# A selective-scan block: x turned by VectorE in 32 by 32 blocks instead of by TensorE

### What does this kernel compute?

```python
# x (4, 1024, 512) float32; DI = 1024 channels, 16 states
xr, gate = split(x @ W_in.T)                       # (4, 1024, 1024) each
xr = xr + t_emb[:, None, :]
xc = silu(causal_depthwise_conv4(xr) + b_conv)
xn = layernorm(xc) * ln_g + ln_b
Bm, Cm, dt = split(xn @ W_xproj.T, 3)              # 16 states each
dt = tanh(dt @ W_dt.T + b_dt) * 0.01
Ad = 1 + dt * (-tanh(A_log))
Bd = Bm * minimum(norm(xn), 1)
for t in range(1024):                              # the scan
    h = clip(h * Ad[t] + Bd[t] * xn[t], -10, 10)
    y[t] = sum_over_states(Cm[t] * h)
out = x + ((y + D * xn) * silu(gate)) @ W_out.T
```

### What does the change do?

The load of x is split in four, one for each 32 partitions, and its access pattern puts the pieces in an order (runs of 32 elements, 128 bytes) in which four 32 by 32 block transposes on VectorE give x_t directly. TensorE's x_transpose and ScalarE's x_out are removed, with their places in the order of PSUM bank a. VectorE does one transpose (128x128) after w of steps 0, 1, 2 and 3 of chunks 0 to 28, and those of the first three chunks before the scan. The first one in a chunk waits for the load and for the last gate product of the chunk before, which still reads the x_t buffer.

```diff
@@ sync
-            sp.dma_start(x_in[:, :], x[:, 0:T, :]).then_inc(x_loaded, DMA)
+            def x_groups(at):
+
+                src = x[:, at, :].rearrange("b t (c a i) -> a t c b i", a=4, c=KC)
+                for a in range(4):
+                    sp.dma_start(x_in[32 * a:32 * a + 32, :].rearrange("p (c b i) -> p c b i", c=KC, b=B), src[a]).then_inc(x_loaded, DMA)
+
+            x_groups(slice(0, T))
...
                 if has(k, -3, NCH - 5):
-                    sp.wait_ge(a_full, turned)
-                    sp.dma_start(x_in[:, :], x[:, bass.ds(at_next, T), :]).then_inc(x_loaded, DMA)
+                    sp.wait_ge(xt_ready, turned)
+                    x_groups(bass.ds(at_next, T))
@@ tensor
-            def x_transpose(k):
-
-                open_a(k, A_XT)
-                if at(k, -3):
-                    pe.wait_ge(vecs_loaded, VECS * DMA)
-                pe.wait_ge(x_loaded, (k + 4) * DMA)
-                for c in range(KC):
-                    mm = pe.transpose(a_bank[:, TOK * c:TOK * c + TOK], x_in[:, P * c:P * c + P], ident_s[:, :])
-                mm.then_inc(a_full, 1)
...
-                    if t == 3 and front1:
-                        x_transpose(k)
@@ scalar
-            def x_out(k, k3):
-
-                act.wait_ge(a_full, job_a(k, A_XT) + 1)
-                act.activation(x_t[k3][:, :, :].rearrange("p a b -> p (a b)"), a_bank[:, :], ACT.Copy).then_inc(xt_ready, 1)
-                act.wait_ge(xt_ready, k + 4)
-                act.sem_inc(a_free, 1)
@@ vector
+            def x_turn(k, c):
+
+                if c == 0:
+                    dve.wait_ge(x_loaded, (k + 4) * (4 * DMA))
+                    if has(k, 0, NCH):
+                        dve.wait_ge(b_full, job_b(k - 1, B_GATE1) + 1)
+                turn = dve.transpose(x_t[k % 3][:, c, :], x_in[:, P * c:P * c + P])
+                if c == KC - 1:
+                    turn.then_inc(xt_ready, 1)
...
                     dve.scalar_tensor_tensor(out=w[:, :], in0=g[:, (t - 1) % RING, :], scalar=par[kp][:, 0, t:t + 1],
                                              in1=xb[t % XB][:, :], op0=ALU.mult, op1=ALU.add).then_inc(x_used, 1)
+                    if t < KC and has(k, 0, NCH - 4):
+                        x_turn(k, t)
                     if has(k, 0, NCH - 3):
                         between(k, kp, (t, 0))
                     dve.wait_ge(x_used, k * T + (t + 1))
                     dve.tensor_scalar(g[:, t % RING, :], w[:, :], LIM, -LIM, ALU.min, ALU.max).then_inc(clipped, 1)
```

More of the change, by code:

```diff
@@ L44 @@
 V_BCONV, V_G, V_B, V_D, V_TEMB, V_ALL = TAPS, TAPS + 1, TAPS + 2, TAPS + 3, TAPS + 4, TAPS + 4 + B
-A_TOK1, A_XT, A_BK0, A_SEL, A_BK1, A_GATE0, A_UT = range(7)
+A_TOK1, A_BK0, A_SEL, A_BK1, A_GATE0, A_UT = range(6)
 B_TOK0, B_XR0, B_XR1, B_GATE1 = range(4)
@@ L53, in job_a @@
     if isinstance(k, int):
-        if k == -3:
-            return 0
         if k == -2:
-            return 4 if place == A_UT else 1 + (A_XT, A_TOK1).index(place)
+            return 2 if place == A_UT else 0
         if k == -1:
-            return 3 if place == A_SEL else 5 + (A_TOK1, A_XT, A_BK0, A_BK1, A_GATE0, A_UT).index(place)
-        if k == NCH - 3:
-            return 7 * k + 11 + (A_TOK1, A_BK0, A_SEL, A_BK1, A_GATE0, A_UT).index(place)
+            return 1 if place == A_SEL else 3 + (A_TOK1, A_BK0, A_BK1, A_GATE0, A_UT).index(place)
         if k == NCH - 2:
-            return 7 * k + 10 + (A_BK0, A_SEL, A_BK1, A_GATE0).index(place)
-    return k * 7 + (11 + place)
+            return 6 * k + 8 + (A_BK0, A_SEL, A_BK1, A_GATE0).index(place)
+    return k * 6 + (8 + place)
 def job_b(k, place):
@@ L382, in one @@
                 np_ = (kp + 1) % 2
-                front1, front2b = has(k, -3, NCH - 4), has(k, -1, NCH - 2)
+                front2b = has(k, -1, NCH - 2)
                 def val(v):
@@ L392, in one @@
                 by_third = [val(k * 3 + (5 + h)) for h in range(2)]
-                turned = val(job_a(k, A_XT) + 1) if front1 else None
+                turned = val(k + 4)
                 at_back, at_prev, at_next = val((k - 2) * T), val((k - 1) * T), val((k + 4) * T)
@@ L584, in chunk_zero @@
             def chunk_zero():
-                x_transpose(-3)
+                pe.wait_ge(vecs_loaded, VECS * DMA)
                 channel_rows()
@@ L596, in chunk_zero @@
                 project_in(y_ps, early_full[1], x_t[0], 1)
-                x_transpose(-2)
                 weight_sums()
@@ L616, in chunk_two @@
                 raw_stats(-1)
-                x_transpose(-1)
                 open_b(-1, B_XR0)
@@ L885, in chunk_zero @@
             def chunk_zero():
-                x_out(-3, 0)
                 channel_rows()
@@ L894, in chunk_zero @@
                 act.wait_ge(taps_free[1], 1)
-                tap_products(-3, 1, y_ps, early_free[1], 0, 2)
-                x_out(-2, 1)
-                tap_products(-3, 1, y_ps, early_free[1], 2, 4)
+                tap_products(-3, 1, y_ps, early_free[1])
                 silu(0, 0, cv)
@@ L924, in chunk_two @@
                 raw_copy(k)
-                x_out(k, 2)
                 deviation(k)
@@ L958, in one @@
                     raw_copy(k)
-                if front1:
-                    x_out(k, k3)
                 if front2a:
@@ L1008, in _ @@
             dve.memset(ones_w[:, :], 1.0).then_inc(consts_set, 1)
+            def x_turn(k, c):
[6 more added lines that the diff above has]
+                    turn.then_inc(xt_ready, 1)
+            for c in range(KC):
+                x_turn(-3, c)
             dve.wait_ge(vecs_loaded, VECS * DMA)
@@ L1118, in one @@
                     if at(k, -3):
+                        for c in range(KC):
+                            x_turn(-2, c)
                         dve.wait_ge(proj_loaded, PROJ * DMA)
@@ L1137, in one @@
                         if at(k, -2):
+                            for c in range(KC):
+                                x_turn(-1, c)
                             dve.wait_ge(w_rows_ready, 1)
```

### What does the profiler show before the change?

How to read it: one execution, slowest core, us unless ns; L and a number is a source line. 1 busy time by engine, 2 the same in 40 slices (tenths; PEclk the granted TensorE clock), 3 DMA queues, 4 the chain that set the end, 5 groups by cost and what they waited for, 6 DMA issues and landing times.

```text
span 1484.0 us, 30338 instructions
## 1 busy us (share of the span) xinstructions
PE 1409.6 (95%) x9696; PEld 861.2 (58%) x9696; DVE 1344.6 (91%) x2540; ACT 957.9 (65%) x2407; POOL 1000.9 (67%) x955
## 2 busy tenths in 40 slices
PE   6679999999999999999999999999999999998884
PEld 6555655566566655656655666665556666654331
DVE  5599999999999999999999999999999999999993
ACT  4776677766667677666767766677776666774100
POOL 2246777777778777777787777777777777775222
PEclk8899999999999999999999999999999999999997
DMA  6333233333323233333323333332333332323300
GB/s 209 66 60 62 57 63 63 81 69 71 80 62 65 63 75 72 68 80 65 66 63 71 75 70 76 71 64 64 66 80 67 73 78 61 64 56 72 73 15 21
DMA packets 155782, 103.07 MB, mean 69 GB/s; under 512 B 74736, under 2 KB 142576, under 8 KB 155520
## 3 DMA queue, kind: packets, MB, share of 16 engines
q1 hardware_dynamic: 155648, 101.34, 31.7%
HBM read 23.71 MB, written 8.39 MB: 22 GB/s over the span
## 4 chain that ended last, share of the span: by engine, by line
PE 85%; DVE 9%; ACT 2%; issue 2%; POOL 1%; DMA 0%; POOLq 0%; SPq 0%; DVEq 0%; ACTq 0%
PE b_bank L444 23%; PE y_ps L480 15%; PE o_ps L503 15%; PE xb L465 12%; PE a_bank L444 8%; DVE w L1169 5%; PE o_ps L517 4%; DVE g L1174 3%; PE a_bank L549 2%; PE o_ps L496 2%; PE b_bank L528 1%; PE a_bank L528 1%; PE a_bank L457 1%; ACT taps L776 1%; PE o_ps L579 0%
## 5 line engine op out<-in xcount | busy, mean ns | idle before, releaser
L1169 DVE SCALAR_TENSOR_TENSOR w<-g,par,xb 128x512 f32<-128x512 f32 x1024 | 764.7, 747 | 54.3 <-PE xb L465 16.4
L1174 DVE TENSOR_SCALAR g<-w 128x512 f32<-128x512 f32 x1024 | 478.0, 467 | 25.8
L444 PEld LDWEIGHTS b_bank<-x_t,w_in_s 128*128 128x128 f32 x2944 | 349.3, 192 | 88.1 <-issue 85.7
L444 PE MATMUL b_bank<-x_t,w_in_s 128*128 128x128 f32 x2944 | 386.2, 281 | 1.7 <-ACT taps L776 0.9
L480 PE MATMUL y_ps<-g,cw 128*32 128x512 f32 x2048 | 276.6, 612 | 3.6 <-DVE g L1174 3.4
L503 PE MATMUL o_ps<-w_out_s,yg 128*128 128x512 f32 x512 | 274.6, 631 | 3.4 <-POOL yg L1214 3.4
L776 ACT ACTIVATE taps<-b_bank,vec_s 128x128 f32<-128x128 f32 x960 | 254.9, 418 | 20.7 <-PE b_bank L444 20.6
L465 PE MATMUL xb<-xs,uw 64*128 64x512 bf16 x1024 | 225.1, 436 | 19.4 <-DVE w L1169 19.3
L465 PEld LDWEIGHTS xb<-xs,uw 64*128 64x128 bf16 x1024 | 73.3, 140 | 178.2 <-issue 80.8
L1205 POOL TENSOR_TENSOR y_sum<-y_sum,d_xn 128x512 f32<-128x512 f32 x64 | 94.3, 1473 | 115.1 <-DVE w L1169 94.0
L444 PEld LDWEIGHTS a_bank<-x_t,w_in_s 128*128 128x128 f32 x1024 | 126.5, 195 | 53.0 <-issue 50.3
(11 more groups left out here) (114 smaller groups left out, 1601.8 us busy)
## 6 DMA issues: line engine op xcount, KB each, us to landing
xs<-parts SPq DMA_DIRECT2D x512, 128.0 KB
x_in<-x_d SPq DMA_DIRECT2D x32, 256.0 KB
uw<-u_turned SPq DMA_DIRECT2D x512, 4.0 KB
x_res<-x_d SPq DMA_DIRECT2D x32, 256.0 KB
out_d<-o_sb SPq DMA_DIRECT2D x32, 256.0 KB
w_in_s<-w_in_d SPq DMA_DIRECT2D x4, 512.0 KB, 7.9
w_in_s<-w_in_d SPq DMA_DIRECT2D x1, 2048.0 KB, 15.6
w_out_s<-w_out_d SPq DMA_DIRECT2D x1, 2048.0 KB, 19.6
```

The source lines that it names most:

```text
L444: mm = pe.matmul(bank[:, TOK * s:TOK * s + TOK], w_in_s[:, c, col0 + chan(jh):col0 + chan(jh) + P], src[:, c, :], start=(c == 0), stop=(c ...
L1169: dve.scalar_tensor_tensor(out=w[:, :], in0=g[:, (t - 1) % RING, :], scalar=par[kp][:, 0, t:t + 1], in1=xb[t % XB][:, :], op0=ALU.mult, op ...
L1174: dve.tensor_scalar(g[:, t % RING, :], w[:, :], LIM, -LIM, ALU.min, ALU.max).then_inc(clipped, 1)
```

### How fast was the old version?

| quantity | value |
|---|---|
| device time, median of 3 runs | 1484.92 us (1484.8 to 1485.35) |
| profiled execution: its own time / its span | 1485.92 us / 1484.0 us |
| TensorE busy | 1409.6 us (95%) |
| VectorE busy | 1344.6 us (91%) |
| ScalarE / GpSimd busy | 957.9 us (65%) / 1000.9 us (67%) |
| chain that ended last, by engine | PE 85%, DVE 9%, ACT 2% |
| q1 (hardware_dynamic) DMA queue | 155648 packets, 101.34 MB, 31.7% |
| SyncE, issue of the first x_in load | 0.75 us |

### What was predicted before the run?

It took VectorE, with 0.4 us of slack a chunk and clips waiting for GpSimd, to bound the changed kernel: 1485 + 67 for the chunks + 2 at the start, about 1554 us, range 1512 to 1580.

### Did it help?

Slower: a run takes 5.6% more time than it did.

| quantity | before | after |
|---|---|---|
| device time, median | 1485.13 us (4 runs, 1484.8 to 1485.6) | 1567.49 us (4 runs, 1566.65 to 1568.73) |
| profiled execution: own time / span | 1485.92 / 1484.0 us | 1568.02 / 1566.2 us |
| w of the first / the last scan step starts at | 87.0 / 1458.0 us | 87.2 / 1539.4 us |
| a chunk in the middle of the scan (w to w, median of chunks 3 to 26) | 43.02 us | 46.11 us |

The ratio is 1.0555, 95% interval [1.0538, 1.0572]. The start is the same within 0.2 us; between the first and the last w of the scan the change adds 81.2 us.

The account below looks back on a forecast made before the run.

Parts of the forecast that it names:

- VectorE has 0.4 us of slack in a chunk: Mid-scan chunk: of the 0.6 us of TensorE transposes leaving, only 0.4 us can be had before VectorE bounds it.
- 0.9 us net for each of the two long ones: Steps 1 and 3: clip behind a transpose waits for GpSimd's y_sum or yg, about 0.9 us lost at each.
- 0.7 us for the shorter one, at step 0: Step 0: transpose ahead of the clip hands the shorter paced GpSimd instruction the lead, about 0.7 us lost.
- 0.1 us for the wait for the gate product: Each chunk: VectorE's wait for the gate product was put at 0.1 us.
- Own time of the transposes: VectorE between w and clip: four transposes at about 0.11 us each, about +0.5 us a chunk.
- 2.3 us a chunk over 29 chunks, 67 us: Scan: all chunk losses less the 0.4 us slack lengthen a chunk by 2.3 us, 67 us over 29 chunks.
- 2 us more at the start for the three more load issues: Kernel start: three more load issues at 0.75 us each add about 2 us.

### Why the prediction held, and which of its terms did not

Main cause. The change makes the kernel 82 us slower (1485.13 to 1567.49 us) because of where VectorE's transposes stand and what they wait for, not because of their own time, 0.07 us each. They stand between w (the first of the two VectorE instructions of a scan step) and the clip (the second) of steps 0 to 3 of each chunk. At steps 1 and 3 GpSimd starts y_sum and yg off the same w, 0.07 to 0.08 us after its end; the clip, 0.03 us after it before the change, now follows after 0.14 or 0.15, so it waits until the GpSimd instruction is through and takes 1.5 us instead of 0.43. These two steps grew by 1.19 and 1.17 us. Summed over the scan, from w to w, steps 1 and 3 add 55.5 us, of which steps 2 and 4 give 6.8 back. With only the order turned round, transpose behind the clip, both steps are back at 1.31 us and the kernel takes 1502.65 us; with only GpSimd's two instructions moved to steps 4 and 5 both are at 1.31 us as well. The second cause is nearly as large, 43.7 us at step 0: the first transpose of a chunk needs the x_t buffer that the gate product of the chunk before still reads, and VectorE stands 1.3 us for it. Step 19, at which VectorE no longer waits for TensorE, gives back 10.7 us. With a fourth buffer and the transposes behind the clip the kernel took 1478.16 us, 7 below the kernel before.

- *VectorE has 0.4 us of slack in a chunk, so TensorE's 0.6 us can't be had in full.* Right. With no transposes in the scan at all a chunk took 42.65 us against 43.02, and the kernel 1474.95 us.
- *At steps with a paced GpSimd instruction the transpose hands GpSimd the lead; 0.9 us net for each of the two long ones.* Right in mechanism, a little short in size: 1.18 each, less 0.11 and 0.19 at the steps behind, which had met the tail of the same GpSimd instruction before. That is 1.03 each. The wait had been read off shift, an instruction of another kind, with two inputs in SBUF. That the clip waits as well could be read off the clip of step 2 in the kernel before, which meets the end of y_sum and takes 0.61 us instead of 0.43:

```profile
735.69 0.61 DVE L1174 TENSOR_SCALAR g<-w 128x512 f32<-128x512 f32 x1
```

- *0.7 us for the shorter one, at step 0.* It did not occur in the changed kernel (the clip of step 0 took 0.39 us), because VectorE stood still there and GpSimd's low part ran in the meantime. With a fourth x_t buffer, which takes the wait away, it did: the clip took 1.05 us and step 0 1.98, 0.73 above before, and the kernel 1541.98 us. The two costs of step 0 hide each other in part.
- *0.1 us for the wait for the gate product.* This is the step that failed. The stall measured 1.27 us, step 0 grew by 1.42, and VectorE idled 39.1 us for it over the kernel. I took it that TensorE, held up less, would run ahead and have the product done. The timeline of TensorE after shows why it doesn't, from the end of one gate product into the next chunk:

```profile
770.98 2.94 PE L446 MATMUL b_bank<-x_t,w_in_s 128*128 128x128 f32 x24
...
779.24 0.44 PE L457 MATMUL xb<-xs,uw 64*128 64x512 bf16 x2 [0.44 <-DVE w L1161]
780.86 1.06 PE L472 MATMUL y_ps<-g,cw 128*32 128x512 f32 x8 [1.18 <-DVE g L1168]
...
789.21 0.43 PE L457 MATMUL xb<-xs,uw 64*128 64x512 bf16 x2 [0.99 <-DVE w L1161]
...
799.38 0.33 PE L531 MATMUL a_bank<-order_s,bcd 128*32 128x32 f32 x16 [0.38 <-ACT d_xn L784]
```

  TensorE gains a lead and has to hand it back: it stands for VectorE's w and its late clip of step 3 (0.44 and 1.18 us), for the w of step 9 (0.99) and for ScalarE's d_xn (0.38), 3.0 us in a chunk that is 3.1 us longer. From step 10 on VectorE runs as fast as before, less the 0.4 us for which it no longer waits at step 19. In the kernel before, the product was done as long after w of step 0, seen in TensorE's row and then VectorE's row of a chunk's start; there nobody on VectorE waited for it:

```profile
774.41 2.94 PE L444 MATMUL b_bank<-x_t,w_in_s 128*128 128x128 f32 x24
```

```profile
775.44 0.75 DVE L1169 SCALAR_TENSOR_TENSOR w<-g,par,xb 128x512 f32<-128x512 f32 x1
```

  The product ends at 777.35, w at 776.19: 1.16 us. In the changed kernel the product ends at 773.92 and w at 772.76: 1.16 us again. That lateness was there to be read, and it came back in full as the stall.

  TensorE's clock is no part of it. In every second one of chunks 4 to 24 of the changed kernel the granted clock fell from 2.4 to 1.2 GHz for 3.4 us behind the wait of 1.18 us (0.50 from 734.70 to 738.10, and 1.00 in the same place a chunk later), and the eight y_ps matmuls took 1.93 us instead of 1.06. Of chunks 6 to 24 those with and without such a stretch take 46.12 and 46.11 us in the mean.

- *Own time of the transposes.* I had counted 0.11 us each. Between w and the clip it is 0.07: with GpSimd's two instructions moved away, steps 1, 2 and 3 take 1.31 us each against the 1.24 of an undisturbed step. Behind the clip, with a fourth buffer, and against the kernel without transposes in the scan, steps 0, 1 and 3 add 0.11, 0.07 and 0.06 us, step 2 nothing, and step 4 gives 0.12 back; a chunk grows by 0.13.
- *2.3 us a chunk over 29 chunks, 67 us.* It was 3.1 us in chunks 4 to 27 (24 of them, 74 us) and 1.1 to 1.9 in chunks 0 to 3 and 28, 6.5 us in all. There GpSimd's instructions come from unrolled code and leave the clip its lead: in the trace of the changed kernel steps 1 and 3 of just these five chunks take 1.31 or 1.32 us, and only step 0 is long (2.73 and 2.74 us in chunks 2, 3 and 28, 3.43 and 4.39 in chunks 1 and 0). That the sum came within 14 us is in part luck: the stall and the two long clips were put too low, and the clip of step 0 and the number of chunks too high.
- *2 us more at the start for the three more load issues.* Not there: the scan starts at 87.2 us instead of 87.0. The four issues of the first load took SyncE 2.81 us instead of 0.75 and those behind came 2.0 us later, but TensorE's first projection started at 10.76 us instead of 12.64. TensorE had no x transposes to do first, and the small weights (vec_s) that it waits for were there at 6.62 us instead of 8.31, though issued later; why they landed sooner is open.

On the shared interface the Trainium skill (SBUF — State Buffer, Who interferes with whom) says that of a VectorE instruction in a 2-port mode and a GpSimd instruction whoever issues first has the shared pair of ports for its whole length, that a VectorE instruction with two SBUF inputs contends with a GpSimd instruction that reads SBUF, and that one with at most one SBUF input outside those modes doesn't contend. The traces fit: the clip waits (1.50 us, behind by 0.06), bcd_part with two SBUF inputs waits (0.77), while w (its other input is in PSUM) and the transpose keep 0.75 and 0.30 us whatever GpSimd does. That the clip runs in a 2-port mode no run here shows by itself.

What stays open: why GpSimd starts up to 0.10 us earlier after w in its loop than in unrolled code. That decides the outcome here, as in unrolled code the clip keeps its lead, by only 0.02 us. No run was made for it, nor for the smaller packets of the load alone; the kernel without transposes in the scan (1474.95 us) and the one with a fourth buffer and the transposes behind the clip (1478.16 us) have those packets too.

### What carries over to other kernels?

Where two engines share an interface and start off the same event, look at the order of their starts to the hundredth of a microsecond before anything is put between: here 0.11 us of delay for the clip made the step 1.2 us longer, and with the same instruction one place later it was 0.07. In these runs the new instruction, which did not wait for GpSimd, did better behind the one that does. When work moves to another engine, list the waits that it takes along, and compare the end of what it waits for with the moment it would run in the old trace; here 1.16 us of lateness came back as a stall of 1.27, because the engine waited for did not get ahead.

### What did the runs show of the hardware that I had not expected?

- A 128x128 f32 block transpose on VectorE spans 0.30 us, but it overlaps the instruction in front of it and shortens the record of the one behind (0.70 instead of 0.75 us), so it adds only 0.07 us to most steps.
- At steps 0, 1 and 3 GpSimd starts 0.14 to 0.18 us after the end of the w that it waits for where its code is unrolled, and 0.07 to 0.09 in its hardware loop.
- The load of x in runs of 128 bytes raised the packets of the hardware queue from 155648 to 219008, and its share of the engines' time from 31.7 only to 32.2%, of a longer span. By these numbers (0.322 x 16 x 1566.2 less 0.317 x 16 x 1484.0 is 542 us, over 63360 packets) an additional packet took under 10 ns, an estimate.
